# A two-branch block (state-space mixing, then a 1x1 convolution): one evacuation reordered in the front, one copy of a normalised result moved from ScalarE to VectorE in the tail

## What was changed

In the front, ScalarE normalises the second quarter of c's input after it evacuates the second tile of a, not before, and VectorE subtracts for the quarters 0, 1 and 2 after the convolution of the same number (quarter 3 stays ahead of its convolution). In the tail, ScalarE writes only the fp16 high half; VectorE computes the fp32 copy with one tensor_scalar (times rs, plus sh) ahead of each subtraction, with a semaphore of its own.

```diff
--- before.py
+++ after.py
@@ -330,6 +330,7 @@
         s_u = sem("s_u")
         s_x1 = sem("s_x1")
         s_x1n = sem("s_x1n")
+        s_x1c = sem("s_x1c")
         s_ost = [sem(f"s_ost{n}") for n in range(KT)]
         block = ctx.enter_context(nc.Block())
 
@@ -964,8 +965,8 @@
                 if shifted(b):
                     b = None
                 for m in range(KT + 1):
-                    if c is not None and m < 2:
-                        normalise(c, m)
+                    if c is not None and m == 0:
+                        normalise(c, 0)
                     if a is not None and m < KT:
                         after(act, s_conv, (a * KT + m - 1) * 3)
                         for n in range(NN):
@@ -973,6 +974,8 @@
                             act.wait_ge(a_ready, a * A_USES + use + 1)
                             nc.scalar.activation(xs[:, m % 2, 1 + n * HALF:1 + (n + 1) * HALF], a_ps[use % A_BANKS][:, :], ACT.Silu,
                                                  bias=in_b[:, m:m + 1], scale=w_back[:, 0:1]).then_inc(a_out[use % A_BANKS], 1)
+                    if c is not None and m == 1:
+                        normalise(c, 1)
                     if c is not None and m == 2:
                         normalise(c, 2)
                         normalise(c, 3)
@@ -1099,11 +1102,8 @@
                             act.wait_ge(s_gn, (norms(a0, c)[1] + 1) * GN)
                             act.wait_ge(c_ready, c_at(c, C_LAST - 1))
                             act.wait_ge(s_x1, (c + 1) * KT * NN)
-                        if kt >= 2:
-                            act.wait_ge(s_cs, c * 2 * KT + KT + kt - 1)
-                        for out in (xn_of(c)[:, 0, kt, :], both_of(c)[kt % 2]):
-                            ins = nc.scalar.activation(out, x1_of(c)[:, kt, :], ACT.Identity, bias=sh[:, 1, kt:kt + 1], scale=rs[:, 1, kt:kt + 1])
-                        ins.then_inc(s_x1n, 1)
+                        nc.scalar.activation(xn_of(c)[:, 0, kt, :], x1_of(c)[:, kt, :], ACT.Identity, bias=sh[:, 1, kt:kt + 1],
+                                             scale=rs[:, 1, kt:kt + 1]).then_inc(s_x1n, 1)
                         if final(c) and kt < 2:
                             result(c - 1, EARLY * NN + 2 + kt)
                     elif a0 is not None:
@@ -1296,11 +1296,14 @@
                     after(dve, s_xna, a0 * KT)
                 if c is not None:
                     after(dve, s_x1n, c * KT)
+                    after(dve, s_x1c, c * KT)
                 if a0 is not None:
                     V.tensor_copy(norm1[:, bass.ds(a0, 1), 0, :].rearrange("p o k -> p (o k)"), rs[:, 0, :])
                     V.scalar_tensor_tensor(norm1[:, bass.ds(a0, 1), 1, :].rearrange("p o k -> p (o k)"), gm[:, 0, :], -1.0, rs[:, 0, :],
                                            ALU.mult, ALU.mult)
                 V.scalar_tensor_tensor(sh[:, which, :], gm[:, which, :], -1.0, rs[:, which, :], ALU.mult, ALU.mult).then_inc(s_gn, 1)
+                if c is not None:
+                    dve.wait_ge(s_gn, (e + 1) * GN)
 
             def late(b, part):
                 if part == 0:
@@ -1335,7 +1338,7 @@
                 if isinstance(a, int) and a == 0:
                     token_ranks(0, 1)
                 for m in range(KT):
-                    if c is not None and m != 2:
+                    if c is not None and m == 3:
                         low_half(c, m)
                     if a is not None and b is not None and m == 1:
                         scan_abs(b)
@@ -1343,10 +1346,10 @@
                         scan_sums(b)
                     if a is not None:
                         conv(a, m)
-                    if c is not None and m == 2:
-                        low_half(c, m)
                     if a is not None and b is not None and m == 1:
                         scan_dt(b)
+                    if c is not None and m < 3:
+                        low_half(c, m)
                     if a is not None and b is not None and m == KT - 1:
                         scan_d(b)
                     if isinstance(a, int) and a == 0:
@@ -1536,6 +1539,9 @@
                     result(c - 1, EARLY * NN + 1)
                 for q in range(KT):
                     if c is not None:
+                        V.tensor_scalar(both_of(c)[q % 2], x1_of(c)[:, q, :], rs[:, 1, q:q + 1], sh[:, 1, q:q + 1],
+                                        ALU.mult, ALU.add).then_inc(s_x1c, 1)
+                        dve.wait_ge(s_x1c, c * KT + q + 1)
                         dve.wait_ge(s_x1n, c * KT + q + 1)
                         V.tensor_tensor(xn_of(c)[:, 1, q, :], both_of(c)[q % 2], xn_of(c)[:, 0, q, :], ALU.subtract).then_inc(s_cs, 1)
                         if final(c) and q < 2:
@@ -1604,6 +1610,7 @@
                     after(pool, s_xna, a0 * KT)
                 if c is not None:
                     after(pool, s_x1n, c * KT)
+                    after(pool, s_x1c, c * KT)
                 nc.gpsimd.tensor_tensor(rs[:, which, :].rearrange("p w k -> p (w k)"), gv[:, which, :].rearrange("p w k -> p (w k)"),
                                         minus_half[:, 0:KT * (which.stop - which.start)], ALU.pow).then_inc(s_rs, 1)
```

## What the kernel has to compute

```python
def mixing(x):                                  # x is gn of the block's input
    xz = silu(in_proj_w @ x + in_proj_b)        # 512 -> 1536 channels
    x_ssm, res, gate = split(xz, 3)
    xf = silu(depthwise_conv3(x_ssm) + dw_b)    # along the 1024 tokens
    dbc = dbc_w @ xf + dbc_b                    # dt, B, C of 2 heads x 8 states
    y = inverse_permute(selective_scan(permute(xf), permute(dbc), A, D))
    y = y * silu(gate) + res
    return silu(out_proj_w @ y + out_proj_b)

x = x + mixing(gn(x))
out = x + (weight @ gn(x) + bias)
```

## The kernel as it stood

| | before |
|---|---|
| median of 3 runs | 1446.54 us (1444.3 to 1447.42) |
| the profiled execution's own time | 1445.72 us |
| span in the profile | 1443.9 us |
| TensorE matmul busy | 1238.7 us (86%) |
| VectorE busy | 811.7 us (56%) |
| ScalarE busy | 714.6 us (49%) |
| GpSimd busy | 429.2 us (30%) |
| GpSimd's row scatters (L1687), 128 | 151.8 us, mean 1186 ns |

### Its profile

The page is one execution under the profiler, slowest core; times in us unless marked ns, Lnnn a source line. Parts: engine busy times, 40 slices in busy tenths (PEclk is TensorE's granted clock), DMA queues, the critical chain, the costliest instruction groups (busy, mean ns, idle before and its releaser), DMA issues.

```text
span 1443.9 us, 16076 instructions
## 1 busy us (share of the span) xinstructions
PE 1238.7 (86%) x5453; PEld 631.5 (44%) x5453; DVE 811.7 (56%) x1193; ACT 714.6 (49%) x977; POOL 429.2 (30%) x451
## 2 busy tenths in 40 slices
PE   1775648899999989998999998999999988897997
PEld 0342423455345454545345454545445444452443
DVE  5855665556565747655564756556573643564333
ACT  3353525444673476455573376355663465325334
POOL 0051625303612073203712083204711171105200
PEclk9976759999999999999999999999999998997998
DMA  6117333200833047200842047201831063301102
GB/s 245 71 44 228 98 123 110 59 30 24 272 97 84 1 144 245 58 29 27 277 106 64 0 164 223 70 17 65 292 71 48 8 232 101 77 30 59 30 1 87
DMA packets 83168, 144.81 MB, mean 100 GB/s; under 512 B 25504, under 2 KB 58288, under 8 KB 80944
## 3 DMA queue, kind: packets, MB, share of 16 engines
q1 hardware_dynamic: 69392, 109.46, 24.0%
q0 software_dynamic: 12288, 34.68, 7.4%
q10 hardware_dynamic: 1440, 0.05, 0.1%
HBM read 92.19 MB, written 51.98 MB: 100 GB/s over the span
## 4 chain that ended last, share of the span: by engine, by line
PE 38%; issue 18%; DVE 14%; ACT 12%; POOL 10%; DMA 6%; SPq 1%; ACTq 0%; DVEq 0%; POOLq 0%
PE c_ps L804 12%; POOL rows L1687 6%; PE c_ps L628 5%; PE c_ps L630 5%; PE c_ps L629 5%; DMA x<-in_x 4%; ACT decay L996 2%; DVE decay L1423 2%; DVE d_rhs L1462 2%; POOL yg L1628 2%; PE a_ps L628 2%; PE a_ps L629 2%; PE a_ps L630 2%; PE b_ps L775 2%; PE b_ps L776 1%
## 5 line engine op out<-in xcount | busy, mean ns | idle before, releaser
L804 PE MATMUL c_ps<-u_xs,out_w 128*128 128x512 f32 x512 | 228.7, 598 | 4.6 <-ACT gr L1036 3.7
L628 PE MATMUL c_ps<-xn,in_w 128*128 128x512 f16 x448 | 172.2, 384 | 22.7 <-ACT gr L1036 21.3
L629 PE MATMUL c_ps<-xn,in_w 128*128 128x512 f16 x448 | 171.5, 383 | 0.0
L630 PE MATMUL c_ps<-xn,in_w 128*128 128x512 f16 x448 | 171.5, 383 | 0.0
L1687 POOL DMA_INDIRECT rows<-rows_sb,idx_a x128 | 151.8, 1186 | 33.5 <-issue 28.8
L1055 ACT ACTIVATE gr<-c_ps,out_b 128x512 f32<-128x512 f32 x64 | 44.0, 687 | 237.8 <-PE c_ps L804 237.8
L1628 POOL DMA_INDIRECT yg<-y_rows,idx_c x128 | 148.1, 1157 | 37.8 <-issue 36.8
L804 PEld LDWEIGHTS c_ps<-u_xs,out_w 128*128 128x128 f32 x512 | 96.7, 191 | 120.5 <-issue 104.9
L628 PE MATMUL a_ps<-decay,in_w 128*128 128x512 f16 x256 | 103.3, 404 | 31.8 <-ACT u_xs L974 16.7
L1607 POOL TENSOR_TENSOR rs<-gv,cst 128x4 f32<-128x4 f32 (+1 forms) x11 | 15.0, 1361 | 371.7 <-DVE gv L1289 371.7
L1658 POOL TENSOR_TENSOR w_own<-w_end,cst 128x256 f32<-128x256 f32 x16 | 9.9, 621 | 375.6 <-DVE w_end L1436 375.6
(11 more groups left out here) (214 smaller groups left out, 2345.2 us busy)
## 6 DMA issues: line engine op xcount, KB each, us to landing
xp<-rows SPq DMA_DIRECT2D x16, 1092.0 KB, 7.4
xa<-in_x SPq DMA_DIRECT2D x8, 2048.0 KB, 9.7
y_rows<-xp SPq DMA_DIRECT2D x16, 1024.0 KB, 4.6
x<-in_x SPq DMA_DIRECT2D x28, 512.0 KB, 4.9
rows_sb<-c_rows SPq DMA_DIRECT2D x56, 256.0 KB, 4.6
out<-x SPq DMA_DIRECT2D x28, 512.0 KB, 3.0
xn<-in_in_w SPq DMA_DIRECT2D x1, 2048.0 KB, 7.8
rows<-rows_sb,idx_a POOLq DMA_INDIRECT x128, 3.1
```

Of the source, the lines that this page charges most:

```text
L628: nc.tensor.matmul(out, w[:, 0, kt, cols], hi[kt], start=kt == 0, stop=False)
L629: nc.tensor.matmul(out, w[:, 0, kt, cols], lo[kt], start=False, stop=False)
L630: mm = nc.tensor.matmul(out, w[:, 1, kt, cols], hi[kt], start=False, stop=kt == KT - 1)
L804: mm = nc.tensor.matmul(c_ps[c_bank(c, use)][:, :], out_w[:, kt, m * P:(m + 1) * P], u[:, kt, :], start=kt == 0, stop=kt == KT - 1)
```

## Measured

The edit hardly moved the run time (+0.29%).

| | before | after |
|---|---|---|
| median of 20 runs each, on the same chip | 1445.51 us | 1449.29 us |
| ratio of after to before | | 1.0029, 95% interval 1.0019 to 1.0038 |
| span in the profile | 1443.9 us | 1447.5 us |
| ScalarE busy | 714.6 us | 680.7 us |
| VectorE busy | 811.7 us | 835.6 us |

The kernel is slower by about 4 us, clear of the measurement's uncertainty. The work moved as planned: 32 passes of 1.23 us left ScalarE, and 32 passes of 0.81 us came to VectorE.

A forecast was written before the change was run, and what follows sets the result against it. The prediction took TensorE's waits on ScalarE's tail writes, the front's input DMA and the last batches' subtractions as the limit. It summed 1446.5 + 1 (six steady steps) - 6.4 (last batches) to about 1441 us, range 1431 to 1451 us.

The forecast's parts named there:

- Two stretches of a steady step, repeated about six times: Tail and front of each steady step: each holds a TensorE wait, 2.11 us in the tail and 3.34 us in the front.
- The last batches: End of the kernel, with no input projection to absorb the gain: 6.4 us faster, from 2, 1.4 and 3 us.
- the 3 us for the tail before them: Tail ahead of the last batches: 3 us of gain counted within the 6.4 us.
- the 2 us for the second-last batch: TensorE's direct wait for the subtraction, up to 5.3 us, in the last batches: 2 us of gain counted.
- In the final tail 1.4 us were counted: TensorE's other direct wait for the subtraction, up to 2.1 us, in the last batches: 1.4 us of gain.
- The steady steps: Six steady steps: 0.8 us gained per step against 1 us lost to slower scatters, about +1 us in all.
- Four more VectorE passes: Each step: they slow GpSimd's scatters, which pace the row loads; cost 0.5 to 3 us, taken as 1 us.
- Each added VectorE pass holds GpSimd for its whole length: Steady steps, strongest slower case: 3.2 us lost per step against 0.8 us gained, giving 1454 us; slower had chance 0.26.
- The direction of the sum: Whole kernel: faster, about 1441 us from 1446.5 us; chance of faster 0.54.

## Looking back

### Why the prediction was wrong

Times after the norm count from the start of GpSimd's `rs` instruction, which every step has once, ahead of its tail. The first mixing step is the one in which the first batch (c = 0) is mixed; five steady steps follow it, and then the last batches.

The prediction was 1441 us, 5 us faster. The kernel became 3.8 us slower, which lies inside the stated range (up to 1451 us) but on the side that had been given a chance of 0.26. The main cause of the measured outcome is the new order of the front in the first mixing step. This step is longer by 3.7 us in the profile (147.0 to 150.7 us), of a measured loss of 3.8 us. In this step alone GpSimd does its four normalisations ahead of the gather, and the third and fourth wait for VectorE's first and second subtraction. Two things delay these. VectorE's new order puts each behind a convolution: they start 23.9 and 29.7 us after the norm instead of 17.9 and 24.6 us, and the gather starts at 34.2 instead of 29.1 us. ScalarE's new order moves its normalisation of the input's second quarter from 20.2 to 25.8 us, behind two evacuations for which ScalarE has to wait, and the second subtraction cannot start before it has ended, at 27.1 us.

ScalarE's order is enough for the loss: moving only that one normalisation, in that one step of the kernel before, made the gather start at 32.6 us, the step 151.5 us long and the kernel slower by the ratio 1.0019 (1.0009 to 1.0029). Putting back ScalarE's and VectorE's order in that one step of the changed kernel made the step 146.9 us and the kernel 0.9991 (0.9978 to 1.0004) of the time before. Putting back VectorE's order alone left the step at 151.5 us. VectorE's new order without ScalarE's was not run. In the changed kernel the second subtraction started 2.6 us after the normalisation had ended, directly behind the convolution, so the trace suggests that VectorE's order would be enough as well; that is argued and not shown.

Point by point:

- "Two stretches of a steady step, repeated about six times": this is the step that failed first. The prediction read one steady front, where ScalarE waited 5.74 us for a quarter from memory, and took it for all six. In the first mixing step the input had long landed: the old order used ScalarE's idle time ahead of the second tile for the normalisation, and the new one leaves it idle. The gather behind four normalisations, which exists in this step alone, was not in the prediction. Missing from the sum: 3.7 us.
- The last batches, counted at 6.4 us of gain: the term was mis-sized. From the last steady step's norm on, the two profiled executions took 289.8 and 288.7 us, 1.1 us of gain, and even that does not last: the five kernels that have the new tail (the changed one and four variants) took 288.7 to 291.3 us, the three without it 289.6 to 289.9 us. Of the 3 us for the tail before them, 2.2 us were there (TensorE began the last convolution 10.8 instead of 13.1 us after the norm), and were waited off again: for the gathered rows of the next mixing TensorE waited 9.5 us, 5.6 us before. That gather began 28.52 us after the norm, 27.15 us before. Of the 2 us for the second-last batch, the first wait for the subtraction shrank from 5.34 to 4.28 us and the later ones with it, but the waits at the next stop, for the last batch's normalised input, grew from 1.39 us to 1.11 and 2.10 us; the step gained 0.5 us. In the final tail 1.4 us were counted, and the work there came earlier by more: the fourth subtraction started 11.9 us after the norm (1419.72 us below), 13.6 us before, and the matmuls behind it 13.2 instead of 14.9 us after it. But they then ran at the lower clock for longer (granted 0.54 over the 5 us below, 0.63 over the same 5 us of the kernel before), and the last matmul was only 0.5 us earlier.

```profile
1419.72 1.23 DVE L1546 TENSOR_TENSOR xn<-rows_sb,xn 128x1024 f16<-128x1024 f32 x1
```

  The same 5 us, from 14.2 us after the last norm, of the kernel after and of the one with both old orders in the first mixing step, which is the same code here (busy times of PE, PEld, DVE, ACT, POOL with counts, then the granted clock):

```profile
1422.00:1427.00 5.00, 5.00 (x15) 1.76 (x13) 0.69 (x1) 0.78 (x1) 0.00 (x0) 0.54 0.00 0
```
```profile
1416.50:1421.50 5.00, 5.00 (x19) 2.02 (x18) 0.87 (x2) 1.55 (x2) 0.00 (x0) 0.79 0.00 0
```

  At 0.79 instead of 0.54 the end took 33.3 us and not 34.5 us (35.0 us before). This is no gain of the kernel, though: in the same execution the step ahead of that norm took 103.9 us at a granted clock of 0.90, against 101.1 us at 0.93 in the kernel after.
- The steady steps, counted at about +1 us over six: right in mechanism for the five that are steady. TensorE left the tail 2.4 us earlier in the step shown (3 us had been said) and 0.4 to 3.0 us earlier over the five, and lost it in the front. Its idle time moved to the fourth tile, 6.08 us in the step shown, and was followed by 4 us of matmuls 0.43 us apart. The five steady steps took 802.1 us before, and 804.7, 801.7 and 801.7 us in three kernels with the changed code (the changed one and two variants that differ from it in the first mixing step alone). The +2.6 us of the first of these is thus no lasting loss.
- Four more VectorE passes, said to cost GpSimd 0.5 to 3 us per step: right for GpSimd, and wrong for what follows from it. The scatters' mean was 1254 to 1298 ns in the five kernels with the new tail and 1185 to 1204 ns in the three without it; against the 1186 ns of the kernel before, that is 1.1 to 1.8 us per step of 16 scatters. But the quarter that the front waits for, whose landing was said to be paced by them, landed 45.5 to 47.4 us after the norm in the five steady steps, 45.3 to 47.3 us before, so none of it is seen there. Where the cost shows is the gather after the last scatters: 28.52 us after the norm in all five kernels with the new tail, 1.4 us later than before.
- "Each added VectorE pass holds GpSimd for its whole length, 3.2 us per step", named as the strongest way to a slower kernel: this is not how it became slower. A scatter is held only for what is left of the pass in which it begins. In the changed kernel 14 of the 128 scatters began inside one of the new passes, with 0.21 to 0.61 us of it left, and each lasted until 0.83 to 0.95 us after its end, as the second line here does with the first; scatters beside no pass of VectorE took 0.96 to 0.99 us.

```profile
676.74 0.81 DVE L1542 TENSOR_SCALAR gr<-x,rs,sh 128x1024 f32<-128x1024 f32 x1
...
677.13 1.26 POOL L1694 DMA_INDIRECT rows<-rows_sb,idx_a  x1 [1.86 <-issue]
```

- The direction of the sum, 5 us faster: wrong by 9 us. Of these, 3.7 us are the first mixing step, 5.3 us the gain at the end that was not there, and the steady steps' 1.6 us and the 1.6 us by which the stretch ahead of the change happened to be shorter cancel. That the last two cancel in this pair of executions is chance.

The page "SBUF — State Buffer" of the Trainium skill, section "Who interferes with whom", says that a VectorE tensor_scalar can take the port pair which GpSimd shares and hold it for the whole instruction, and that GpSimd's DMA descriptors wait meanwhile. The traces agree for the scatters that begin inside such a pass: they lasted until 0.83 to 0.95 us after its end.

The page "TensorE: Matmul & The Clock Gate" of the Trainium skill, section "Wait — 56ns, not 53.3ns?", gives 426.7 ns from start to start for 512 columns at the lower clock and 215.7 ns at the higher. The traces agree: 0.43 and 0.22 us.

What stays open: whether VectorE's new order alone would cost the same; and whether the new tail alone costs up to 0.3% or nothing, as its interval begins at 1.0000 (the kernel with both old orders in the first mixing step has the same tail, at 0.9978 to 1.0004). Why the lateness of the first gather is not passed on one for one (5.1 us later gives a step 3.7 us longer, 3.5 us later gives 4.4 to 4.5 us) is placed by the traces but not tested. At the output projection of the mixing TensorE was 3.7 us late in the changed kernel and 2.8 us late with ScalarE's order moved alone; in the latter it then waited 1.88 us more, 91.7 us after the norm, for an operand of the scan (`wide`) from VectorE, a wait of 0.18 us before, and the pairs of matmuls behind it took 0.85 us and not 0.43 us.

### What to carry to other kernels

Before an instruction is reordered in a pipeline with a fill and a drain, read each special step as well as a steady one: the first mixing step waited for other things than the five after it, and a reorder that was neutral in those cost 3.7 us there. Ask of the instruction that moves back who waits for it on other engines, not only who waits for the one that moves ahead; here the chain ran over three engines to a gather. When one order is put back and nothing is won, another may impose nearly the same delay: the loss went away only with both put back. A lead on one engine is worth nothing while the next join is held by a DMA or a gather: the 0.4 to 3.0 us won in the steady tails were waited off each time.

### What the hardware showed that was not expected

An indirect DMA that GpSimd issued while VectorE was inside a two-input pass on SBUF was held until that pass had ended. In the kernel before, 16 scatters began inside a subtraction with 0.70 to 0.97 us of it left, and took 1.54 to 1.83 us, always until 0.83 to 0.86 us after its end. A scatter issued before the subtraction began was not held (0.96 to 0.99 us), and neither were the five that began inside a tensor_reduce of VectorE with 0.79 to 3.43 us left (0.96 to 0.98 us). So what counts is where in a pass the scatter falls, and the mean over 128 rose by only 68 to 112 ns with 32 passes more.

After an idle time of 6.08 us the matmuls ran at the lower clock level for 4.2 us (725.8 to 730.1 us), so that joining two waits into one moved the slow stretch, which had followed the old wait too, one tile later. In the final tail the same code with the same waits was granted 0.54 of the full clock in one execution and 0.79 in another over the same 5 us; the end was 1.2 us shorter in the second, and the step ahead of it 2.8 us longer.
